# Router gates of a dense mixture made per chunk, inside the first expert's pass

## What was changed

The gate stage is gone. Expert 0 gets a pass of its own, unrolled over the 8 chunks; experts 1 to 7 keep their loops. While the pass works on chunk j, VectorE normalises chunk j+1 behind the first hidden split, TensorE transposes it behind the fourth up projection and makes its logits ahead of the down matmuls, and turns them behind the first down tile. The entmax chain runs once for each chunk on 4 tiles, between the last hidden split and the gated sum. The transposes and logits use two of the four PSUM banks of the up projections, so in this pass the up projections alternate between the two others. For odd blocks ScalarE makes the high part of the hidden values with a second relu. The first expert's weights are split by ScalarE (high parts), VectorE (low part of W1) and GpSimd (low part of W2), and the biases are loaded behind the weights. The diff is complete but for the cut part of the old gate stage and of the entmax chain, whose other instructions are as before, on 4 tiles in place of 32.

```diff
--- before.py
+++ after.py
@@ -1647,197 +1647,88 @@
 E1, F1 = 8, 1024
-def stage_gates(nc, io, H, mv, rstd, xh, xl, logit, ident, first_load, first_split):
...
-def entmax(nc, dve, st, chain, root, take_root, logit, gate):
...
+class Entmax:
+
+    def __init__(self, nc, dve, st, chain, take_root):
+        self.nc, self.dve, self.chain, self.count, self.take_root = nc, dve, chain, 0, take_root
+        self.ranked, self.cut = st.sb("ranked", [P, CTILES, E1]), st.sb("cut", [P, CTILES, E1])
+        self.total, self.inverse = st.sb("total", [P, 2, CTILES, E1]), st.sb("inverse", [P, E1])
+        self.tau, self.mass, self.slope = (st.sb(n, [P, CTILES]) for n in ("tau", "mass", "slope"))
+        for k in range(E1):
+            self.step(nc.vector.memset(self.inverse[:, k:k + 1], 1.0 / (k + 1)))
+
+    def step(self, ins):
+
+        self.count += 1
+        ins.then_inc(self.chain, 1)
+        self.dve.wait_ge(self.chain, self.count)
+
+    def __call__(self, logit, root, gate):
+
+        r, v, step = slice(0, ROWS), self.nc.vector, self.step
+        ranked, cut, total, inverse = self.ranked, self.cut, self.total, self.inverse
+        tau, mass, slope = self.tau, self.mass, self.slope
+        wide = lambda t: t[r, :].unsqueeze(2).broadcast_to([ROWS, CTILES, E1])
+        per_k = inverse[r, :].unsqueeze(1).broadcast_to([ROWS, CTILES, E1])
+
+        def over(x):
+
+            step(v.tensor_tensor(cut[r, :, :], x, wide(tau), ALU.subtract))
+            step(v.tensor_scalar(cut[r, :, :], cut[r, :, :], 0.0, None, ALU.max))
+
+        for t in range(CTILES):
+            v.max(ranked[r, t, :], logit[r, t, :]).then_inc(self.chain, 1)
+        self.count += CTILES
+        self.dve.wait_ge(self.chain, self.count)
...
+        step(v.tensor_scalar(root[r, :, :], root[r, :, :], 0.0, None, ALU.max))
+        self.take_root()
+        step(v.tensor_tensor(total[r, 0, :, :], total[r, 0, :, :], root[r, :, :], ALU.subtract))
...
+        step(v.scalar_tensor_tensor(gate, cut[r, :, :], THRESH, cut[r, :, :], ALU.is_gt, ALU.mult))
 
 
 def stage_gated(nc, io, H, mv, rstd, ident, out):
     with Stage(nc, "gm") as st:
         sb, ps, sem = st.sb, st.ps, st.sem
         xh, xl = sb("xh", [P, DK, B * S], R32), sb("xl", [P, DK, B * S], R32)
-        logit, root = sb("logit", [P, TILES, E1]), sb("root", [P, TILES, E1])
+        logit, root = sb("logit", [P, CTILES, E1]), sb("root", [P, CTILES, E1])
+        xn = sb("xn", [P, CTILES, D])
+        wr, wrs, br = sb("wr", [P, DK, E1]), sb("wrs", [P, DK, 2, E1], R32), sb("br", [P, 1])
+        across = sb("across", [P, CHUNK])
         raw1, raw2 = sb("raw1", [P, DK, F1]), sb("raw2", [P, FT, D])
         w1h, w1l = sb("w1h", [P, DK, F1], R32), sb("w1l", [P, DK, F1], R32)
         w2 = sb("w2", [P, FT, 2, D], R32)
@@ -1859,22 +1750,19 @@
             since(sp, w2_split, e * 2)
             sp.dma_start(raw2[:, :, :], io["gm_w2"][ds(e, 1), :, :].rearrange("o (k p) f -> p (o k) f", p=P)).then_inc(raw2_loaded, 16)
 
-        def first_split(pool):
-            for raw, high, low, got, done in ((raw1, w1h[:, :, :], w1l[:, :, :], raw1_loaded, w1_split), (raw2, w2h, w2l, raw2_loaded, w2_split)):
-                pool.wait_ge(got, 16)
-                split_high(nc.gpsimd, high, raw[:, :, :]).then_inc(done, 1)
-                pool.wait_ge(done, 1)
-                split_low(nc.gpsimd, low, raw[:, :, :], high).then_inc(done, 1)
-
-        stage_gates(nc, io, H, mv, rstd, xh, xl, logit, ident, lambda sp: load(sp, 0), first_split)
         hid = [sb(f"hid{i}", [P, CHUNK]) for i in range(2)]
         hh, hl = sb("hh", [P, FT, CHUNK], R32), sb("hl", [P, FT, CHUNK], R32)
-        up = [ps(f"up{i}", [P, 512]) for i in range(4)]
+        up_pair = ps("up_pair", [P, DK, 512])
+        up = [ps("up0", [P, 512]), ps("up1", [P, 512]), up_pair[:, 0, :], up_pair[:, 1, :]]
+        wr_loaded, wr_split, xn_done, xt_mm, high_out, low_out, logit_mm, logit_out = (
+            sem(n) for n in ("wr_loaded", "wr_split", "xn_done", "xt_mm", "high_out", "low_out", "logit_mm", "logit_out"))
+        across_mm, across_out = sem("across_mm"), sem("across_out")
+        first_halved, first_high = sem("first_halved"), sem("first_high")
         down = [ps(f"down{i}", [P, 512]) for i in range(CTILES)]
 
         def experts(eng, body, prepare=lambda e: None, between=lambda e: None):
 
-            with eng.Fori(0, E1 - 1) as e:
+            with eng.Fori(1, E1 - 1) as e:
                 prepare(e)
                 with eng.Fori(0, NCHUNK) as j:
                     body(e, j, e * NCHUNK + j)
@@ -1883,10 +1771,15 @@
             with eng.Fori(0, NCHUNK) as j:
                 body(E1 - 1, j, (E1 - 1) * NCHUNK + j)
 
+        FIRST = NCHUNK * FT
+
         with nc.Block() as block:
 
             @block.sync
             def _(sp):
+                sp.dma_start(wr[:, :, :], io["ga_wr"].rearrange("(k p) e -> p k e", p=P)).then_inc(wr_loaded, 16)
+                sp.dma_start(br[0:E1, :], io["ga_br"]).then_inc(wr_loaded, 16)
+                load(sp, 0)
                 sp.dma_start(b1[:, :, :], io["gm_b1"].rearrange("p (e f) -> p e f", e=E1)).then_inc(b_loaded, 16)
                 sp.dma_start(b2[:, :, :].rearrange("p e d -> p (e d)"), io["gm_b2"].broadcast_to([P, E1 * D])).then_inc(b_loaded, 16)
 
@@ -1902,6 +1795,8 @@
 
             @block.gpsimd
             def _(pool):
+                pool.wait_ge(w2_split, 1)
+                split_low(nc.gpsimd, w2l, raw2[:, :, :], w2h).then_inc(w2_split, 1)
                 with pool.Fori(1, E1) as e:
                     for raw, high, low, done in ((raw1, w1h[:, :, :], w1l[:, :, :], w1_split), (raw2, w2h, w2l, w2_split)):
                         pool.wait_ge(done, e * 2 + 1)
@@ -1912,22 +1807,28 @@
                 dve.sem_inc(split, HIDS)
                 dve.sem_inc(added, BANKS)
 
+                roots = [0]
+
                 def take_root():
+                    roots[0] += 1
                     dve.sem_inc(root_ready, 1)
-                    dve.wait_ge(root_taken, 1)
-
-                entmax(nc, dve, st, chain, root, take_root, logit, gate)
-                dve.wait_ge(b_loaded, 32)
-
-                def body(e, j, c):
-                    for f in range(FT):
-                        k = c * FT + f
-                        dve.wait_ge(relued, k + 1 + BANKS)
-                        if f == 0:
-                            dve.wait_ge(down_mm, c * CTILES + DOWNS)
-                        split_high(nc.vector, hh[:, f, :], hid[f % 2][:, :]).then_inc(halved, 1)
-                        dve.wait_ge(halved, k + 1)
-                        split_low(nc.vector, hl[:, f, :], hid[f % 2][:, :], hh[:, f, :]).then_inc(split, 1)
+                    dve.wait_ge(root_taken, roots[0])
+
+                def normalise(j):
+                    since(dve, xt_mm, j)
+                    for t in range(CTILES):
+                        normalise_rows(nc, H, mv, rstd, xn[0:ROWS, t, :], j * CTILES + t).then_inc(xn_done, 1)
+
+                def low_parts(j):
+                    tok = slice(j * CHUNK, (j + 1) * CHUNK)
+                    dve.wait_ge(high_out, j + 1)
+                    split_low(nc.vector, xl[:, :, tok], up_pair[:, :, 0:CHUNK], xh[:, :, tok]).then_inc(low_out, 1)
+
+                def logits_out(j):
+                    dve.wait_ge(logit_mm, j + 1)
+                    nc.vector.tensor_copy(logit[0:ROWS, :, :], up_pair[0:ROWS, 1, 0:CTILES * E1].rearrange("p (t e) -> p t e", t=CTILES)).then_inc(logit_out, 1)
+
+                def gather(e, j, c):
                     for t in range(CTILES):
                         tile = j * CTILES + t
                         row = H[0:ROWS, ds(tile, 1), :].rearrange("p a d -> p (a d)")
@@ -1947,14 +1848,93 @@
                         dve.wait_ge(low_added, c * CTILES + t + 1)
                         nc.vector.scalar_tensor_tensor(row, down[t][0:ROWS, 0:D], g, row, ALU.mult, ALU.add).then_inc(added, 1)
 
+                entmax = Entmax(nc, dve, st, chain, take_root)
+                normalise(0)
+                dve.wait_ge(wr_loaded, 32)
+                split_high(nc.vector, wrs[:, :, 0, :], wr[:, :, :]).then_inc(wr_split, 1)
+                dve.wait_ge(wr_split, 1)
+                split_low(nc.vector, wrs[:, :, 1, :], wr[:, :, :], wrs[:, :, 0, :]).then_inc(wr_split, 1)
+                low_parts(0)
+                dve.wait_ge(w1_split, 1)
+                split_low(nc.vector, w1l[:, :, :], raw1[:, :, :], w1h[:, :, :]).then_inc(w1_split, 1)
+
+                def first(j):
+                    logits_out(j)
+                    for f in range(FT):
+                        k = j * FT + f
+                        dve.wait_ge(relued, k + 1 + BANKS)
+                        if f % 2 == 0:
+                            if f == 0:
+                                dve.wait_ge(down_mm, j * CTILES + DOWNS)
+                            split_high(nc.vector, hh[:, f, :], hid[f % 2][:, :]).then_inc(first_halved, 1)
```

(148 more changed lines are left out.)

178 lines of the change are left out of this document (31 added, 147 removed).

## What the kernel has to compute

```python
def _L1_ffn_ref(x, Wr, br, W1, b1, W2, b2):     # x is the layer-normed h; E = 8, F = 1024
    xt = x.reshape(B * S, D)
    logits = (xt @ Wr + br) / TEMP
    gates = entmax_bisect(logits)               # alpha 1.5, over the 8 experts
    gates = jnp.where(gates > THRESH, gates, 0.0)
    h = jax.nn.relu(jnp.einsum('td,edf->etf', xt, W1) + b1[:, None, :])
    y = jnp.einsum('etf,efd->etd', h, W2) + b2[:, None, :]
    out = jnp.einsum('etd,te->td', y, gates)
    return out.reshape(B, S, D)
...
h = h + _L1_ffn_ref(_layernorm(h, axis=-1), L1_ffn_Wr, L1_ffn_br, L1_ffn_W1, L1_ffn_b1, L1_ffn_W2, L1_ffn_b2)
```

## Where the time went without the edit

| what | value |
|---|---|
| time, median of 3 runs | 3114.14 us (3113.28 to 3115.51) |
| profiled execution: time, span of the core | 3112.95 us, 3110.8 us |
| busy: PE, DVE, ACT, POOL | 89%, 60%, 33%, 14% of the span |
| mean granted TensorE clock: whole span, 1612 to 1657 us | 0.913, 0.78 |
| gate transposes of the first chunk start | 1616.65 us |
| first up matmul; entmax, first to last instruction | 1657.38 us; 1656.66 to 1675.9 us |
| mean of one: relu (L1964), cast (L65), low part (L69) of 128x500 | 679, 473, 679 ns |
| weight copy on ACT (L1971); weight low part on POOL (L69) | 1904 ns; 4720 ns |

### Profiler output for the unedited kernel

The page is one execution under the profiler, slowest core; times in us unless marked ns, Lnnn a source line. Parts: engine busy times, 40 slices in busy tenths (PEclk is TensorE's granted clock), DMA queues, the critical chain, the costliest instruction groups (busy, mean ns, idle before and its releaser), DMA issues. The chain is left out here.

```text
span 3110.8 us, 50527 instructions
## 1 busy us (share of the span) xinstructions
PE 2776.5 (89%) x16122; PEld 2394.9 (77%) x16122; DVE 1868.0 (60%) x4603; ACT 1038.6 (33%) x1967; POOL 449.7 (14%) x445
## 2 busy tenths in 40 slices
PE   7689899875596199999968999999999999999998
PEld 6678888875364188888956888888888888888887
DVE  6456566543212567777767575666666666576765
ACT  1167667660121133434322232222222222232222
POOL 2223222202332211212120010010101000010100
PEclk9889999995555599999988999999999999999999
DMA  3299998951354456566621000000000000000000
GB/s 114 73 289 280 289 286 277 290 161 30 110 163 112 109 146 151 136 149 145 148 61 41 0 27 0 0 27 0 27 0 27 0 13 14 0 27 0 7 20 26
DMA packets 172950, 293.65 MB, mean 94 GB/s; under 512 B 15815, under 2 KB 131290, under 8 KB 168358
## 3 DMA queue, kind: packets, MB, share of 16 engines
q1 hardware_dynamic: 165718, 283.78, 32.6%
q0 software_dynamic: 7120, 8.51, 0.9%
HBM read 164.05 MB, written 132.29 MB: 95 GB/s over the span
## 5 line engine op out<-in xcount | busy, mean ns | idle before, releaser
L2002 PE MATMUL gm_down<-gm_w,gm_hh 128*125 128x512 f32 x2048 | 722.2, 395 | 5.3 <-DVE gm_hl L69 5.3
L1964 ACT ACTIVATE gm_hid<-gm_up,gm_b 128x500 f32<-128x500 f32 x512 | 347.5, 679 | 990.7 <-PE gm_up L1993 937.3
L2003 PE MATMUL gm_down<-gm_w,gm_hl 128*125 128x256 f32 x2048 | 575.2, 281 | 0.0
L2002 PEld LDWEIGHTS gm_down<-gm_w,gm_hh 128*125 128x125 f32 x2048 | 379.6, 185 | 103.4 <-DVE gm_hl L69 9.8
L1993 PE MATMUL gm_up<-gm_xh,gm_w1h 128*128 x1024 | 403.6, 394 | 13.2 <-ACT gm_hid L1964 11.5
L1993 PE MATMUL gm_up<-gm_xl,gm_w1h 128*128 x1024 | 401.8, 392 | 0.0
L1993 PE MATMUL gm_up<-gm_xh,gm_w1l 128*128 x1024 | 399.8, 390 | 0.0
L2003 PEld LDWEIGHTS gm_down<-gm_w,gm_hl 128*125 128x125 f32 x2048 | 380.7, 186 | 2.9
L69 DVE TENSOR_TENSOR gm_hl<-gm_hid,gm_hh 128x500 fp32r<-128x500 f32 x512 | 347.7, 679 | 17.5
L1942 DVE SCALAR_TENSOR_TENSOR H<-gm_down,gm_gate,H 125x256 f32 x256 | 122.0, 481 | 374.5 <-PE gm_down L2003 374.5
L65 DVE CAST gm_hh<-gm_hid 128x500 fp32r<-128x500 f32 x512 | 242.2, 473 | 101.6 <-ACT gm_hid L1964 94.1
(11 more groups left out here) (306 smaller groups left out, 4995.0 us busy)
## 6 DMA issues: line engine op xcount, KB each, us to landing
rel_t<-at_ts SPq DMA_DIRECT2D x16, 2048.0 KB, 14.8
fe_stk<-z_pieces SPq DMA_DIRECT2D x16, 2048.0 KB, 16.1
at_bias<-rel_t SPq DMA_DIRECT2D x16, 2000.0 KB, 8.8
rel_t<-at_ts SPq DMA_DIRECT2D x16, 1024.0 KB, 10.2
at_bias<-rel_t SPq DMA_DIRECT2D x16, 1024.0 KB, 9.4
gm_raw<-in_gm_w SPq DMA_DIRECT2D x16, 1024.0 KB, 5.1
q_pieces<-at_qp SPq DMA_DIRECT2D x96, 128.0 KB, 7.3
k_pieces<-at_kp SPq DMA_DIRECT2D x96, 128.0 KB, 6.2
```

The source lines that it names most:

```text
L1964: nc.scalar.activation(hid[f % 2][:, :], up[f % 4][:, 0:CHUNK], ACT.Relu, bias=b1[:, ds(e, 1), f:f + 1].rearrange("p a f -> p (a f)")).the ...
L2002: nc.tensor.matmul(down[t][0:ROWS, :], hh[:, f, rows], w2[:, f, :, :].rearrange("p a d -> p (a d)"), start=(f == 0), stop=False)
L2003: last = nc.tensor.matmul(down[t][0:ROWS, 0:D], hl[:, f, rows], w2h[:, f, :], start=False, stop=(f == FT - 1))
```

## Measured

The kernel needs nearly the same time, 0.37% less.

The changed kernel takes 3104.69 us, median of 7 runs (3098.76 to 3108.95), against 3115.35 us (3113.28 to 3124.35) for the kernel before in the same job: a ratio of 0.9963, with a 95% interval of 0.9951 to 0.9975. It is faster by 10.7 us.

A forecast was written before the change was run, and what follows sets the result against it. TensorE bounds the expert loops, but VectorE's serial stretch was expected to lengthen the first expert's chunks to about 27.3 us. Sum: 40 - 36 + 2.5 - 3, 3 us faster, giving 3111 us, range 3098 to 3125.

The forecast's parts named there:

- the early start: Ahead of the expert loops: up projections start near 1629 us, the first chunk's end near 1644 instead of 1684.3; gain 40 us.
- W1's low part: Before the first up projection: splitting off the low part of W1 takes about 2.8 us, 679 ns for 500 columns, times four.
- VectorE's serial stretch of entmax and gated sum: After a chunk's last up block: 2.2 us to the last split, near 10 of entmax, 5.0 of gated sum, ending 17 us later.
- TensorE stops behind the fourth up block: Within a chunk: with only two up banks, TensorE waits there for the next normalise (1.4 us); chunk followed to about 27.3 us.
- The forecast's own other case: In the chunks: TensorE alone bounds, 25 us a chunk, total about 3098 us; no chance of its own given.
- ScalarE's second relu: In each chunk: ScalarE's double relus delay the last splits; no size of its own given.
- the low part of the transposes: In each chunk, on VectorE: takes 1.2 us and delays the last splits.
- preparing no successor: The last chunk readies no next chunk, which takes 2.5 us off the 36 us given back.
- The passage to expert 1: Between first and second expert: the copy of expert 1's W1 waits for the last square root, about 3 us of stall.

## Looking back

### Why the prediction was right in its direction and wrong in its reasons

The main cause of the measured outcome is the early start. (A chunk is 500 of the 4,000 tokens; its up blocks are its eight up projections with their relus; an interval runs from one chunk's last relu to the next chunk's.) Expert work no longer waits for the transposes, logits and gates of all 4,000 tokens: the first chunk's last up block comes 28.8 us after the last layer norm's root in place of 71.4, a gain of 42.6 us. Gate work inside the chunks gives 26.6 us of it back, and a collision of GpSimd with VectorE at the passage to the second expert, expert 1, 6.8 us. What is left is 9.2 us in the traces, 10.7 us in the medians. The forecast of 3 us gain stood in a range from 3098 to 3125 us, with a chance of 0.40 for faster, so the direction was barely claimed, and three errors of different sign went into it.

**The early start was foreseen at 40 us, and is 42.6.** The steps of the path were read rightly: W1's arrival, its copy and low part, W2's copy and the first logits. The up projections were forecast to start near 1629 us and started at 1629.13, but that closeness is luck: the layer norm's root came 1.39 us later in the trace after than in the trace before, from which the forecast was read. Counted from the root, the start was forecast at 16.0 us and came at 14.7. W1's low part took 2.29 us where 2.8 had been put down and was done at 1626.93 us; last came W2's copy, which had waited 1.07 us for its load and ended at 1627.6 us, and behind it in ScalarE's queue the first logits' bias, done at 1628.15 us. The stretch from there to the last up block took 14.0 us where 15 had been put down, at a mean granted clock of 0.88. Of the gain, 29.6 us are the gate stage that stood in front of the first up projection. The other 13.0 us are the entmax chain behind it: with the chain left out of the kernel before, the way from the first up projection to the end of the chunk's up blocks fell from 27.0 to 13.1 us.

Part of the 29.6 us is a collision that the change removed with the stage, and that the forecast did not name. In the kernel before, GpSimd splits the first expert's weights while VectorE normalises the third and the fourth chunk. The rows before: two of GpSimd's operations, VectorE's two long groups, and TensorE's transposes between them.

```profile
1623.16 4.50 POOL L69 TENSOR_TENSOR gm_w1l<-gm_raw,gm_w1h 128x2048 fp32r<-128x2048 f32 x1
...
1629.64 4.55 POOL L69 TENSOR_TENSOR gm_w<-gm_raw,gm_w 128x2048 fp32r<-128x2048 f32 x1
...
1620.83 8.88 DVE L881 TENSOR_SCALAR ga_xn<-H,mv,rstd 125x256 f32 x4
...
1630.73 4.57 DVE L881 TENSOR_SCALAR ga_xn<-H,mv,rstd 125x256 f32 x4
...
1629.84 1.92 PE L1744 MATMUL ga_xt_ps<-ident,ga_xn 125*128 125x125 f32 x8 [6.01 <-DVE ga_xn L881]
```

Such a group of four rows takes 1.37 us in the later chunks, so VectorE lost 10.7 us here, and the transposes of these two chunks start 10.2 and 5.5 us after those ahead of them in place of about 2.5. In the changed kernel ScalarE and VectorE split W1, and GpSimd's one operation, 4.54 us from 1627.67 us on, meets on VectorE only a copy of 0.19 us. By these rows some 10 of the 42.6 us come from the split leaving GpSimd. That is an estimate: no run moved the split alone.

**The length of a chunk was missed, in size and in reason.** The prediction let VectorE's serial stretch of entmax and gated sum set the chunk, at 27.3 us, and took 33.5 us back; the intervals take 26.0 us and give 26.6 us back. The failed step is the claim that TensorE stops behind the fourth up block until VectorE has normalised the next chunk. The forecast's own other case, that TensorE alone bounds the chunk, came nearer in kind, but it had 25 us, without the 1.0 us of waits named below. With the chain left out of seven chunks, VectorE was busy 7.2 us less in each and the interval did not move. These are TensorE's rows in one chunk of the changed kernel: the turn of the logits, the first up projection behind the down matmuls, the transposes, and the first logits matmul.

```profile
1673.72 0.60 PE L1984 MATMUL gm_up_pair<-ident,gm_across 8*125 8x8 f32 x4
...
1682.76 0.39 PE L2004 MATMUL gm_up<-gm_xh,gm_w1h 128*128 128x500 f32 x1
...
1688.44 1.02 PE L1968 MATMUL gm_up_pair<-ident,gm_xn 125*128 125x125 f32 x8
...
1695.52 0.40 PE L1978 MATMUL gm_up_pair<-gm_xh,gm_wrs 128*8 128x500 f32 x1 [0.27 <-DVE gm_xl L69]
```

The down matmuls end and the up projections start at 1682.76 us, 13.5 us after the last relu of the chunk before, where 13 had been put down. VectorE ends its gated sum at 1685.3 us, 16.1 us after that relu where 17 had been put down, and has normalised by 1687.86 us. TensorE gets to the transposes only at 1688.44 us. So VectorE is in time by 0.6 us, because TensorE has four up projections to do first. The serial stretch was put down at 17 us (2.2 to the last split, 10 for the chain, 5.0 for the gated sum) and took 16.1 (1.9, 9.4 and 4.7). By these rows that 1 us would have turned the slack of 0.6 us into a wait of some 0.4 us. The rest of the distance from 26.0 to 27.3 us was followed and not summed in the forecast, so no term of it can be named.

What fills 26.0 us is then TensorE: 22.1 us as before, 0.8 us of transposes, 1.35 us of logits and about 0.7 us for the turn with its restart, by the differences of start times in the timeline, and 1.0 us of short waits. The waits of the same chunk, in total us, times and longest:

```profile
PEld gm_up L2004 <- ACT gm_hh L1920: 0.9, 2, 0.5
PEld gm_up_pair L1978 <- DVE gm_xl L69: 0.7, 1, 0.7
PE gm_up_pair L1978 <- DVE gm_xl L69: 0.3, 1, 0.3
```

PEld is TensorE's weight load. Two waits are for ScalarE's second relu and one, in both lower lines, is for the low part of the transposes. The forecast had named both as delays. A direct test bears the reading out: with four of the six logits matmuls left out, 0.9 us of TensorE's time, an interval fell from 26.0 to 25.6 us, and the transposes now waited for VectorE, for 0.25 us. The last interval, which has no transposes, fell by the whole saving, from 25.4 to 24.45 us. The two engines stand that close.

**The last chunk was credited with 2.5 us for preparing no successor.** The forecast has no working for it. The last interval is 25.4 us against 26.0, so that was worth 0.6 us.

**The passage to expert 1 was priced at 3 us and costs 6.8, by a mechanism the prediction did not have.** The passage is the stretch from the first expert's last relu to the first hidden split of expert 1's second chunk. The prediction held that W1's copy stands behind the last square root in ScalarE's queue. That is so, and TensorE waits 2.65 us for W1's low part, which GpSimd makes from it. But with the copy moved ahead of the root the passage took 44.5 us against 44.3. What costs is that GpSimd's split of expert 1's weights (two low parts) now falls on the last entmax chain. GpSimd's two operations, and VectorE's steps meanwhile:

```profile
1833.47 4.57 POOL L69 TENSOR_TENSOR gm_w1l<-gm_raw,gm_w1h 128x2048 fp32r<-128x2048 f32 x1 [201.27 <-ACT gm_w1h L1951]
1838.05 4.60 POOL L69 TENSOR_TENSOR gm_w<-gm_raw,gm_w 128x2048 fp32r<-128x2048 f32 x1
```

```profile
1833.62 0.19 DVE L1711 TENSOR_REDUCE gm_slope<-gm_cut 125x4 f32<-125x32 f32 x1
1833.84 0.18 DVE L1712 RECIPROCAL gm_slope<-gm_slope 125x4 f32<-125x4 f32 x1
1834.06 4.02 DVE L1713 TENSOR_SCALAR gm_mass<-gm_mass 125x4 f32<-125x4 f32 x1
1838.11 4.57 DVE L1714 TENSOR_TENSOR gm_mass<-gm_mass,gm_slope 125x4 f32<-125x4 f32 x1
1842.71 0.16 DVE L1715 TENSOR_TENSOR gm_tau<-gm_tau,gm_mass 125x4 f32<-125x4 f32 x1
...
1849.19 0.41 DVE L65 CAST gm_hh<-gm_hid 128x500 fp32r<-128x500 f32 x1
```

A reduce and a reciprocal still take 0.2 us while GpSimd works. The next step, a tensor_scalar on 4 elements a partition, lasts 4.02 us, until GpSimd's first operation ends at 1838.04. The following tensor_tensor lasts 4.57 us, until the second ends at 1842.65. The same two steps take 0.17 and 0.16 us where GpSimd is idle. The chain ends 8.3 us late, the first hidden split of expert 1 comes at 1849.19 us, and with four up banks full TensorE stops:

```profile
1838.62 0.49 PE L2004 MATMUL gm_up<-gm_xh,gm_w1h 128*128 x1 [2.65 <-POOL gm_w1l L69]
...
1851.23 0.79 PE L2004 MATMUL gm_up_pair<-gm_xh,gm_w1h 128*128 x1 [4.18 <-ACT gm_hid L1944]
```

With GpSimd's two operations cut to 16 columns and the chain whole, the passage fell from 44.3 to 35.9 us, and TensorE did not wait for W1 though its copy still stood behind the root. The Trainium skill says on its page "SBUF — State Buffer", under "Who interferes with whom", that VectorE and GpSimd share one pair of SBUF ports, that a VectorE instruction with two inputs in SBUF, or a tensor_scalar in its two-port mode, contends for the pair with a GpSimd instruction that reads SBUF, that a tensor_reduce never does, and that the one that comes second is blocked until the other's instruction is done. This trace agrees: the two steps last 4.02 and 4.57 us, each until a GpSimd operation ends, and the reduce 0.19 us. Which mode the tensor_scalar ran in no row shows. The kernel before shows the same blocks at the same passage:

```profile
1841.25 6.03 DVE L1935 SCALAR_TENSOR_TENSOR H<-gm_b,gm_gate,H  x4
...
1853.22 4.27 DVE L65 CAST gm_hh<-gm_hid 128x500 fp32r<-128x500 f32 x1 [0.56 <-ACT gm_hid L1964]
```

Four gated bias rows take 6.03 us there in place of 1.67, and a cast 4.27 us in place of 0.42. TensorE has its down matmuls and up projections to do meanwhile. Neither the blocks nor the chain cost much alone: with the last chunk's chain left out and GpSimd's operations whole (VectorE stopped for 6.05 and 3.92 us) the passage took 37.7 us, with the chain whole and GpSimd cut short 35.9, and with both 44.3. Only a stopped chain, with the gated sum and the next splits behind it, outlasts the work that covers it.

**The sum.** Forecast: 40 - 33.5 - 3, which is 3.5 and was put down as 3 us faster. Measured: 42.6 - 26.6 - 6.8, or 9.2 us. The early start gained 2.6 us more than forecast, the chunks took 7 us less, and the passage took 3.8 us more; the last error hid part of the other two.

### What to carry to other kernels

Work taken out of a serial prologue and put into a loop that TensorE bounds costs what it adds to TensorE, each time round; here 2.9 us of work and 1.0 us of waits a chunk, seven times, gave 26.6 of 42.6 us back. Before another engine's chain is called the limit, lay it against what TensorE can do first without it: a difference of 0.6 us decided here which engine sets the chunk. And when a chain of small VectorE steps moves in time, look at what GpSimd does in its new place, since here a two-input step, a tensor_scalar, a copy and a cast each waited for a whole GpSimd instruction. The same look at the old place pays too: the stage that this change took apart held about 10 us of such stops, which a smaller change, the weight split taken off GpSimd, might have saved by itself; no run tried it.

### What the runs showed of the hardware that was not expected

An instruction of 4 elements a partition, worth 0.17 us, took 4.02 us because a 4.57 us GpSimd operation was under way, and the next took 4.57 us because GpSimd's second operation had started 0.06 us ahead of it. Moving ScalarE's W1 copy ahead of the root, and with it GpSimd's first operation, moved the first block to an earlier step of the chain (a copy of 32 elements a partition, 4.56 us) and changed the passage by 0.2 us only.

The untouched part ahead of the change ended between 1607.97 and 1621.76 us over eight traces. What makes it vary is open; the spread is more than the whole effect of the change, which is why the stretches are counted from the root.
